# Ten row buffers instead of six, and the first group's result gathers in one burst, in a two-layer gated block with a mixture of experts

## The chip, the cores and the metric

The kernel runs on one core of one Trainium2 chip. The metric is the device time of one execution in microseconds. The engines are named as the profile names them: PE is the matrix engine (TensorE), PEld its weight loads, DVE the vector engine, ACT the scalar engine, POOL the GpSimd engine, SP the sync engine that issues plain DMAs.

## The reference, cut to what matters

`x` is (2, 1024, 256), taken as 2048 tokens in 16 tiles of 128. Four updates follow each other:

```python
x = x + tanh(g_xattn[0]) * attention(layernorm(x), ctx)      # 64 context keys
x = x + tanh(g_ffn[0])   * moe(layernorm(x))                 # 16 experts, the best 2 of each token
x = x + tanh(g_xattn[1]) * (layernorm(x) @ W1.T + mean(ctx) @ W2.T + b)
x = x + tanh(g_ffn[1])   * ffn(layernorm(x))                 # 256 -> 1024 -> 1024 -> 1024 -> 256

def moe(x):                                                  # plus x itself
    scores = softmax(x @ gate_w);  w, idx = top_k(scores, 2);  w = w / sum(w)
    h = silu(x @ w1[e]) * (x @ w3[e])                        # per chosen expert e, 256 -> 128
    y = sum over the chosen e of w_e * (h @ w2[e])           # 128 -> 256
```

## The kernel before, in words

The tokens form four groups of four tiles. The kernel has three stages. First comes the attention and the routing. Then comes a **block loop**: the 4096 pairs of token and expert are sorted by expert into 47 blocks of 128 rows (`NBLK`), and the loop works through one block after the other. Last come the four feed-forward groups (`ffn`), which are nearly all matmuls.

In the block loop the engines do this for block `i`, each engine in its own fixed order and with semaphores between them:

- **POOL** gathers the 128 rows of block `i` from `xb_dram` by an indirect DMA (L659) into a row buffer. `NXG` buffers are used in turn, so gather `i` waits until PE has turned the rows of block `i - NXG` (semaphore `b_tx`).
- **PE** in step `i` turns the rows of block `i + 2` by a matmul with the identity (`turns`, L1848; the hidden rows of an earlier block with it, L1851), multiplies block `i` by the expert's two first matrices (`gate_up`, L1611 to L1613), and block `i - 4` by its last matrix (`down`, the same lines).
- **ACT** copies the turned rows (L1503), applies SiLU (L1507) and copies the result to `yb` (L1517). **DVE** makes the low halves of the turned rows (`low(i + 2)`, L1017) and the product (`product(i)`, L1133). **SP** stores `yb` to `ys_dram` (L477).

The first feed-forward group needs its input as soon as the loop ends, so its preparation is woven into the loop. For the group's four tiles `j`: POOL gathers the tokens' two expert results back from `ys_dram` (`gather_rows`, L640, eight gathers, at POOL steps `Y_AT`), after it has read four counts (`stored`) that say how many stores must have landed. DVE adds them to `X` (`ADD_AT`) and takes statistics (`STAT_AT`). From here on the steps run in two halves `q` of two tiles. POOL makes a root (`ROOT2_AT`), PE turns `X` (`TURN3_AT`, L1894), ACT and DVE split it in a high and a low part (`HIGH3_AT`, `LOW3_AT`), POOL adds a context row to `X` (`ROW_AT`, L648, after PE's turn), PE multiplies by `W1` (`PART_AT`), DVE adds the product and takes the statistics of the sum (`X3_AT` and the step behind it), POOL makes the next root (`ROOT3_AT`, L588), DVE normalises (`NORM_AT`), PE turns again (`TURN4_AT`), ACT and DVE split again (`HIGH4_AT`, `LOW4_AT`). Every number in these tables is the step `i` of the engine that does the work, and the work stands at the end of that step. On POOL it stands behind gather `i` and ahead of gather `i + 1`.

The feed-forward weights come as 44 panels of 256 KB. The first `NRAW` of them are loaded during the loop (SP, L375), the rest behind it. DVE rounds panels 0 to 7 within the loop (L1138), ACT the others (`round_panels`, L1529).

## Time and profile before

| what | us |
|---|---|
| median of 3 runs | 496.26 (494.42 to 496.59) |
| profiled execution, its own time | 495.52 |
| its span, first to last instruction | 493.2 |
| first row gather on POOL | 61.43 |
| first matmul of the feed-forward stage | 151.87 |
| PE busy | 474.9 (96%) |
| DVE, ACT, POOL busy | 313.5, 217.3, 147.9 |
| mean granted PE clock | 0.992 |

Matmuls of one chain overlap in the profile, so "PE busy" counts the time in which at least one was under way. Below, T(n) is the start of the matmul that turns the rows of block `n` (the rows "PE L1848"); step `i` of PE begins with T(i + 2). Positions are microseconds from the start of the span.

### The profile page before, as it was taken

The numbers are of one execution on the slowest core, as the hardware profiler recorded it, in microseconds if no ns is written. First come the engines' busy times: TensorE is split into PE (matmuls) and PEld (weight loads), VectorE is DVE, ScalarE is ACT, GpSimd is POOL, SyncE is SP. The second block draws the span as 40 slices with busy tenths as digits, with TensorE's granted clock in tenths as the row PEclk, the third lists the DMA queues.
The fourth block names the chain that finished last, engine by engine and source line by source line (L and its number), as shares of the span: only waits on it lengthen the run. The fifth ranks groups of instructions, "written<-read, shape, count | busy, mean of one in ns | idle before, by whom it ended". The sixth has DMA issues, their size and how long they took to land.

```text
span 493.2 us, 7860 instructions
## 1 busy us (share of the span) xinstructions
PE 474.9 (96%) x2754; PEld 409.4 (83%) x2754; DVE 313.5 (64%) x850; ACT 217.3 (44%) x444; POOL 147.9 (30%) x154
## 2 busy tenths in 40 slices
PE   8979999978998999999999999999999999999996
PEld 8868889977996788888878888987888898888886
DVE  4988989947775775575468647356964735554523
ACT  4679937756576955313362212245121124512110
POOL 1777677767822412010531201062120101000000
PEclk9999999999899999999999999999999999999999
DMA  8977536987635584211311320041121002022101
GB/s 287 370 268 253 169 97 171 316 269 225 193 112 182 181 275 163 86 41 46 116 56 43 91 59 2 0 129 48 59 85 45 1 1 85 23 64 78 30 1 50
DMA packets 34481, 58.82 MB, mean 119 GB/s; under 512 B 4545, under 2 KB 18369, under 8 KB 34370
## 3 DMA queue, kind: packets, MB, share of 16 engines
q1 hardware_dynamic: 29776, 47.12, 29.4%
q0 software_dynamic: 3840, 10.49, 7.5%
q10 hardware_dynamic: 818, 0.61, 0.4%
q8 instruction: 25, 0.41, 0.4%
q14 instruction: 22, 0.18, 0.1%
HBM read 47.85 MB, written 14.42 MB: 126 GB/s over the span
## 4 chain that ended last, share of the span: by engine, by line
PE 75%; DMA 5%; POOL 4%; DVE 2%; issue 2%; ACT 1%; POOLq 0%
PE bank L2036 24%; PE bank L2037 24%; PE bank L2005 6%; PE bank L2008 6%; PE bank L2069 3%; PE bank L2068 3%; PE bank L1611 2%; DMA y_first<-ys_dram,slots 2%; PE bank L1612 2%; PE bank L1613 2%; POOL xg L659 2%; DMA xg<-xb_dram,perm 2%; POOL xg_more L659 1%; PE bank L1848 1%; DMA ys_dram<-yb 1%
## 5 line engine op out<-in xcount | busy, mean ns | idle before, releaser
L1585 ACT ACTIVATE sg<-bank,colv 128x512 f32<-128x512 f32 x64 | 44.1, 690 | 176.6 <-PE bank L2037 176.6
L2036 PE MATMUL bank<-Ah,Wr 128*128 128x512 f32 x256 | 100.2, 391 | 0.0
L2036 PE MATMUL bank<-Bh,Wr 128*128 128x512 f32 x256 | 99.9, 390 | 0.0
L2037 PE MATMUL bank<-Al,Wr 128*128 128x512 f32 x256 | 99.7, 390 | 0.0
L2037 PE MATMUL bank<-Bl,Wr 128*128 128x512 f32 x256 | 99.7, 389 | 0.0
L2036 PEld LDWEIGHTS bank<-Ah,Wr 128*128 128x128 f32 x256 | 48.0, 188 | 11.1 <-DVE Al L1298 0.8
L2037 PEld LDWEIGHTS bank<-Bl,Wr 128*128 128x128 f32 x256 | 48.1, 188 | 9.8
L2036 PEld LDWEIGHTS bank<-Bh,Wr 128*128 128x128 f32 x256 | 48.1, 188 | 9.8
L2037 PEld LDWEIGHTS bank<-Al,Wr 128*128 128x128 f32 x256 | 48.1, 188 | 9.7
L1311 DVE CAST Ah<-sg 128x512 fp32r<-128x512 f32 x32 | 13.6, 426 | 60.1 <-ACT sg L1585 60.1
L1611 PE MATMUL bank<-EL,turned 128*128 (+1 forms) x133 | 41.9, 315 | 0.3 <-ACT yb L1517 0.3
L583 POOL TENSOR_TENSOR rstd<-veps,mhalf 128x4 f32<-128x4 f32 x6 | 8.4, 1400 | 107.9 <-DVE veps L760 61.1
L1571 ACT ACTIVATE sg<-bank,colv 128x512 f32<-128x512 f32 x32 | 22.1, 690 | 38.1 <-PE bank L2008 37.5
L1294 DVE SCALAR_TENSOR_TENSOR sg<-bank,colv,sg 128x512 f32<-128x512 f32 x32 | 24.0, 751 | 22.9 <-ACT sg L1571 22.6
L1613 PE MATMUL bank<-EH,turned 128*128 (+1 forms) x133 | 38.0, 286 | 0.0
L1612 PE MATMUL bank<-EH,turned 128*128 (+1 forms) x133 | 38.0, 286 | 0.0
L1311 DVE CAST Bh<-sg 128x512 fp32r<-128x512 f32 x32 | 13.6, 426 | 37.9 <-ACT sg L1585 37.9
L2005 PE MATMUL bank<-xTh,Wr 128*128 128x512 f32 x96 | 37.7, 393 | 0.0
L2008 PE MATMUL bank<-xTl,Wr 128*128 128x512 f32 x96 | 37.6, 392 | 0.0
L659 POOL DMA_INDIRECT xg<-xb_dram,perm x32 | 31.7, 991 | 9.2 <-issue 7.1
L1017 DVE TENSOR_TENSOR turned<-bank,turned 128x384 fp32r<-128x384 f32 (+1 forms) x47 | 24.8, 527 | 10.1 <-ACT turned L1503 9.9
L2069 PE MATMUL bank<-Wr,Al 128*128 128x256 f32 x128 | 30.9, 283 | 0.0
(295 smaller groups left out, 1025.6 us busy)
## 6 DMA issues: line engine op xcount, KB each, us to landing
Wraw<-panels SPq DMA_DIRECT2D x44, 256.0 KB, 4.1
stage<-panels SPq DMA_DIRECT2D x44, 256.0 KB, 2.7
ES<-experts SPq DMA_DIRECT2D x16, 384.0 KB, 5.3
ys_dram<-yb SPq DMA_DIRECT2D x47, 128.0 KB
ys_dram<-x SPq DMA_DIRECT2D x1, 1920.0 KB, 8.3
X<-x SPq DMA_DIRECT2D x3, 512.0 KB, 7.1
xb_dram<-xb SPq DMA_DIRECT2D x3, 512.0 KB, 4.7
out<-outb SPq DMA_DIRECT2D x3, 512.0 KB, 3.3
```

Source lines behind the costliest of these rows:

```text
L659: eng.indirect_dma_start(out=rows, out_offset=None, in_=xb_dram, in_offset=bass.IndirectOffsetOnAxis(ap=perm[:, i:i + 1], axis=0)).then_in ...
L1017: eng.tensor_tensor(low_[:, w], bank_t[b][:, w], high_[:, w].bitcast(F32), ALU.subtract).then_inc(b_xl, 1)
L1311: own(eng.tensor_copy(h[0][:, m, :], sg[:, r, :]))
L1585: eng.activation(sg[:, (8 * layer + m) % 3, :], bank[m % 4][:, :], ACT.Gelu, scale=colv[:, c + m:c + m + 1]).then_inc(f_act[m], 1)
L1611: mm(dst, lhs[0], rhs[1], start=first, stop=False)
L1612: mm(dst, lhs[1], rhs[0], start=False, stop=False)
L1613: return mm(dst, lhs[0], rhs[0], start=False, stop=last)
L2005: mm(dst, w[:, u, k, :], x_high[:, k, :], start=k == 0, stop=False)
L2008: ins = mm(dst, w[:, u, k, :], x_low[:, k, :], start=False, stop=k == DK - 1 and not general)
L2036: mm(bank[m % 4][:, :], Wr[:, base:base + P], h[0][:, k, :], start=k == 0, stop=False)
L2037: ins = mm(bank[m % 4][:, :], Wr[:, base:base + P], h[1][:, k, :], start=False, stop=k == FK - 1 and not general)
L2069: ins = mm(dst, hA[1][:, k, j * P:(j + 1) * P], w, start=False, stop=k == FK - 1)
```

## The change

Four things are edited. The row buffers grow from six to ten; the four new ones (`xg_new`) lie where panels 14 and 15 will come. So only 14 panels are loaded within the loop, and panels 14 and 15 come first of those behind it; ACT's rounding of them moves accordingly. The eight result gathers of the first group, which stood behind POOL's row gathers 28 to 38, all stand behind row gather 31. And the tables of the group's other steps are set anew.

```diff
-NRAW = 16
+NRAW = 14
-FIRST_PAN = NRAW + (3 * 4 * 4 * 256) // (4 * 512)
+FIRST_PAN = 16 + (3 * 4 * 4 * 256) // (4 * 512)
-Y_AT = (28, 29, 31, 32, 34, 35, 37, 38)
-ROOT2_AT, ROW_AT, ROOT3_AT = (37, 45), (38, 45), (44, 46)
-ADD_AT, STAT_AT = (25, 28, 31, 36), (26, 29, 33, 37)
-TURN3_AT, HIGH3_AT, LOW3_AT, PART_AT, X3_AT = (30, 37), (31, 38), (32, 39), (33, 40), (34, 41)
-NORM_AT, TURN4_AT, HIGH4_AT, LOW4_AT = (43, 45), (44, 47), (45, 48), (46, 48)
+Y_AT = (31, 31, 31, 31, 31, 31, 31, 31)
+ROOT2_AT, ROW_AT, ROOT3_AT = (34, 38), (35, 39), (40, 44)
+ADD_AT, STAT_AT = (26, 28, 30, 32), (27, 29, 31, 33)
+TURN3_AT, HIGH3_AT, LOW3_AT, PART_AT, X3_AT = (30, 36), (31, 37), (32, 38), (33, 39), (34, 40)
+NORM_AT, TURN4_AT, HIGH4_AT, LOW4_AT = (42, 45), (43, 46), (44, 47), (45, 47)
-NXG = 6
+NXG, NXG_OLD = 10, 6
...
-        put = over(w_off + 4 * NRAW * PANEL, e_off)
+        xg_new = nc.alloc_sbuf_tensor_at("xg_new", [P, NXG - NXG_OLD, D], F32, offset=w_off + 4 * PANEL * NRAW)
+        put = over(w_off + 4 * 16 * PANEL, e_off)
...
-            b = (i + NXG - 1) % NXG
-            return (xg[:, b, :] if b < 4 else xg_more[:, b - 4, :]), dma_xg[b], 16 * (i // NXG + 1)
+            b = (i + NXG_OLD - 1) % NXG
+            rows = xg[:, b, :] if b < 4 else xg_more[:, b - 4, :] if b < NXG_OLD else xg_new[:, b - NXG_OLD, :]
+            return rows, dma_xg[b], 16 * (i // NXG + 1)
...
-                if i in Y_AT:
-                    gather_rows(0, [Y_AT.index(i)])
+                gather_rows(0, [n for n in range(TOPK * TG) if Y_AT[n] == i])
...
-                    if g == 0:
+                    if g == 0 and (m == 0 or m > 2):
                         round_panels(1)
...
-                            round_panels(3 if m else 2)
+                            round_panels(3)
```

The tables set the order on POOL. Here is POOL's queue before, from the four counts on. `xg` and `xg_more` are row gathers, `y_first` the result gathers, `rstd` the roots, `X<-X,crow` the added context row.

```order
L668 TENSOR_LOAD stored
L668 ISA x2
L640 DMA y_first_177<-ys_dram,slots 128x256
L659 DMA xg_more<-xb_dram,perm 128x256
L640 DMA y_first_178<-ys_dram,slots 128x256
L659 DMA xg_more<-xb_dram,perm 128x256
L659 DMA xg<-xb_dram,perm 128x256
L640 DMA y_first_177<-ys_dram,slots 128x256
L659 DMA xg<-xb_dram,perm 128x256
```

Result gathers and row gathers alternate; the counts stand between row gathers 28 and 29. The same place of the changed kernel:

```order
L661 DMA xg_new<-xb_dram,perm 128x256
L670 TENSOR_LOAD stored
L670 ISA x2
L642 DMA y_first_178<-ys_dram,slots 128x256
L642 DMA y_first_179<-ys_dram,slots 128x256
L642 DMA y_first_178<-ys_dram,slots 128x256
L642 DMA y_first_179<-ys_dram,slots 128x256
L642 DMA y_first_178<-ys_dram,slots 128x256
L642 DMA y_first_179<-ys_dram,slots 128x256
L642 DMA y_first_178<-ys_dram,slots 128x256
L642 DMA y_first_179<-ys_dram,slots 128x256
L661 DMA xg_new<-xb_dram,perm 128x256 x3
```

The counts (four loads, one of them shown) now stand behind row gather 31, and all eight result gathers stand between row gathers 31 and 32. Further down, before, POOL's last instructions of the loop, from row gather 39 on:

```order
L659 DMA xg<-xb_dram,perm 128x256 x2
L659 DMA xg_more<-xb_dram,perm 128x256 x2
L659 DMA xg<-xb_dram,perm 128x256 x2
L588 TENSOR_TENSOR rstd<-veps,mhalf 128x2
L659 DMA xg<-xb_dram,perm 128x256
L588 TENSOR_TENSOR rstd<-veps,mhalf 128x2
L648 TENSOR_TENSOR X<-X,crow 128x512
L659 DMA xg<-xb_dram,perm 128x256
L588 TENSOR_TENSOR rstd<-veps,mhalf 128x2
```

The second half's row addition stands ahead of row gather 46 alone, and its last root behind all row gathers. In the changed kernel, from row gather 36 on:

```order
L661 DMA xg<-xb_dram,perm 128x256 x3
L590 TENSOR_TENSOR rstd<-veps,mhalf 128x2
L661 DMA xg_more<-xb_dram,perm 128x256
L650 TENSOR_TENSOR X<-X,crow 128x512
L661 DMA xg_more<-xb_dram,perm 128x256
L590 TENSOR_TENSOR rstd<-veps,mhalf 128x2
L661 DMA xg_new<-xb_dram,perm 128x256 x4
L590 TENSOR_TENSOR rstd<-veps,mhalf 128x2
L661 DMA xg<-xb_dram,perm 128x256 x2
```

The second half's row addition now stands ahead of row gathers 40 to 46, and its last root ahead of row gathers 45 and 46.

## Rows read from the trace of the kernel before

**Rows 1.** The page, chain that ended last, shares by engine.

```profile
PE 75%; DMA 5%; POOL 4%; DVE 2%; issue 2%; ACT 1%; POOLq 0%
```

**Rows 2.** Windows: stretch and its length, busy us of each engine, PE clock, DMA share, GB/s.

```profile
106.00:112.00 6.00, 2.72 (x16) 2.31 (x15) 1.81 (x5) 1.54 (x4) 4.47 (x6) 0.82 0.79 242
112.00:118.00 6.00, 6.00 (x47) 5.99 (x48) 5.27 (x17) 3.80 (x10) 4.72 (x5) 0.89 0.63 184
118.00:124.00 6.00, 3.96 (x31) 3.64 (x31) 3.52 (x9) 3.25 (x10) 4.65 (x6) 0.96 0.88 283
124.00:130.00 6.00, 6.00 (x42) 6.00 (x42) 3.02 (x10) 2.25 (x7) 5.06 (x5) 0.76 0.38 111
152.00:484.00 332.00, 332.00 (x1620) 277.98 (x1621) 193.33 (x408) 114.10 (x178) 48.90 (x38) 1.00 0.24 73
```

**Rows 3.** Timeline of PE in the block loop: start, us, instruction, [idle before].

```profile
104.47 0.38 PE L1848 MATMUL bank<-ident,xg 128*128 128x128 f32 x2
...
109.08 0.41 PE L1848 MATMUL bank<-ident,xg_more 128*128 128x128 f32 x2 [3.05 <-DMA xg_more<-xb_dram,perm]
...
115.18 0.38 PE L1848 MATMUL bank<-ident,xg 128*128 128x128 f32 x2
117.02 0.38 PE L1848 MATMUL bank<-ident,xg 128*128 128x128 f32 x2
...
123.56 0.58 PE L1611 MATMUL bank<-W1l,xTh_first 128*128 128x256 f32 x1 [2.04 <-DVE xTl_first L1164]
...
126.29 0.63 PE L1848 MATMUL bank<-ident,xg_more 128*128 128x128 f32 x2
```

**Rows 4.** Timeline of PE from T(42) to the first feed-forward matmul.

```profile
135.75 0.38 PE L1848 MATMUL bank<-ident,xg_more 128*128 128x128 f32 x2
...
138.78 0.38 PE L1848 MATMUL bank<-ident,xg 128*128 128x128 f32 x2
140.18 0.38 PE L1848 MATMUL bank<-ident,xg 128*128 128x128 f32 x2
...
142.99 0.38 PE L1848 MATMUL bank<-ident,xg 128*128 128x128 f32 x2
...
149.00 0.66 PE L1894 MATMUL bank<-ident,xn_first 128*128 128x128 f32 x4 [1.12 <-DVE xTl_first L1164]
...
151.87 0.50 PE L2005 MATMUL bank<-xTh_first,Wr 128*128 128x512 f32 x1 [0.47 <-ACT yb L1517]
```

**Rows 5.** Timeline of POOL: the gathers around the counts.

```profile
97.97 1.09 POOL L659 DMA_INDIRECT xg<-xb_dram,perm  x1 [0.30 <-PE bank L1851]
101.65 1.19 POOL L640 DMA_INDIRECT y_first<-ys_dram,slots  x1 [2.60 <-DMA ys_dram<-yb]
103.14 0.95 POOL L659 DMA_INDIRECT xg_more<-xb_dram,perm  x1 [0.30 <-issue]
104.40 0.95 POOL L640 DMA_INDIRECT y_first<-ys_dram,slots  x1 [0.30 <-issue]
```

**Rows 6.** Timeline of POOL at the end of the loop.

```profile
135.59 0.72 POOL L588 TENSOR_TENSOR rstd<-veps,mhalf 128x2 f32<-128x2 f32 x1
136.30 1.29 POOL L648 TENSOR_TENSOR X<-X,crow 128x512 f32<-128x512 f32 x1
137.76 1.02 POOL L659 DMA_INDIRECT xg<-xb_dram,perm  x1 [0.17 <-issue]
```

**Rows 7.** By tile, issue to landing: xg, then xg_more, then y_first.

```profile
DMA to landing us min/median/max: 2.7/2.9/4.9
...
DMA to landing us min/median/max: 2.7/3.9/5.8
...
DMA to landing us min/median/max: 2.9/4.2/5.7
```

**Rows 8.** Timeline of DVE, last instruction of the second half's statistics.

```profile
143.04 0.17 DVE L1159 TENSOR_SCALAR veps<-mv 128x2 f32<-128x2 f32 x1
```

**Rows 9.** Timeline of SP: the panel loads behind the loop.

```profile
154.29 20.34 SPq L375 DMA_DIRECT2D Wraw<-panels  x15
```

More of the change, by code:

```diff
@@ L271, in flamingo_kernel @@
         xg = nc.alloc_sbuf_tensor_at("xg", [P, 4, D], F32, offset=xn_off)
-        xg_more = nc.alloc_sbuf_tensor_at("xg_more", [P, NXG - 4, D], F32, offset=wlo_off - 4 * (NXG - 4) * D)
-        put = over(w_off + 4 * NRAW * PANEL, e_off)
+        xg_more = nc.alloc_sbuf_tensor_at("xg_more", [P, NXG_OLD - 4, D], F32, offset=wlo_off - 4 * (NXG_OLD - 4) * D)
+        xg_new = nc.alloc_sbuf_tensor_at("xg_new", [P, NXG - NXG_OLD, D], F32, offset=w_off + 4 * PANEL * NRAW)
+        put = over(w_off + 4 * 16 * PANEL, e_off)
         y_first = [put(f"y_first{r}", [P, TG, D]) for r in range(TOPK)]
```

## The prediction

> **What bounds the kernel now.** I read the chain that ended last first: PE holds 75% of it [rows 1]. Then the windows: from 152 to 484 us PE is busy in all 332 of 332 us at full clock [rows 2]. The feed-forward stage cannot be shortened by anything in this change, so it shifts with its first matmul, at 151.87 [rows 4]. The question is only when the block loop ends. Within the loop PE loses time in two places above all [rows 2]: 3.05 us before T(29), waiting for a row gather, and 2.04 us before the product with `W1`, waiting for DVE [rows 3]. After each wait the granted clock falls from 2.4 to 1.2 GHz for a while: 0.82 and 0.89 in the two windows of 6 us from 106, which is 3.5 us at half clock and so 1.7 us lost; 0.96 and 0.76 in the two from 118, the same 1.7 us [rows 2]. I use 1.7 us as the price of the clock behind any PE wait of 2 us or more.
>
> POOL is the engine to watch. A gather takes 0.95 us and the next begins 0.30 later, 1.255 us apart (103.14 to 104.40), and the gap is 0.30 too where it is put down to a buffer that comes free [rows 5]. An undisturbed PE step takes 1.40 us (138.78 to 140.18) [rows 4]. So POOL is hardly faster than PE, and it has eight extra gathers to place. Its lead over PE is small: gather 28 is issued at 97.97 and used at 104.47 [rows 3, 5].
>
> **Part 1, ten buffers.** A buffer more lets a gather start earlier only where it waits for a buffer. Before, the gap of such a gather is the same 0.30 as of one that does not wait [rows 5], so POOL goes no faster up to gather 31. Gain 0. What the buffers allow is that gathers 29 to 31 come ahead of the counts. With gather 28 ending at 99.06 and steps of 1.255, they are issued at 99.36, 100.61 and 101.87, the last ending at 102.82. The wait of 2.60 us that POOL had there is gone, since the store it waited for landed before 101.65, and so is PE's wait of 3.05 at T(29): T(31) would now come at 104.47 + 3 x 1.40 = 108.67 and T(32) at 110.07.
>
> **Part 2, the burst.** Ahead of the first result gather stand the four loads of the counts. They were under the wait of 2.60 us, so their cost is between 0 and 2.5; I take 1.2, the middle, since one row bounds it from above and nothing from below. The Trainium skill, "DMA: Bandwidth & Descriptors", section "Latency and other measured facts", gives a floor of about 600 ns for a `tensor_load`; by that the four would cost 2.4 us, which the wait would just have hidden, and the sum would be 1.2 us higher. No row shows the loads themselves.
>
> So the first result gather comes at 104.0 and the eight take 8 x 1.255 = 10.0: row gather 32 is issued at 114.05. Landing takes 2.7 to 5.8 us [rows 7]; in this crowded stretch I take 3.3. T(32) = 117.35 instead of the possible 110.07. This is the wait that takes the place of the one removed: PE stands for some 7 us, in one or two pieces. A first piece comes from DVE: its step 26 now waits for the first two results (issued by 105.3, landed at about 109.4 by the median of 4.2 [rows 7]), and PE's T(31) needs the product behind it. It lies wholly within the wait for gather 32 and costs nothing of its own.
>
> From T(32): T(33) is 1.84 later with X's turning in between (115.18 to 117.02 [rows 3]), plus 1.7 for the clock; T(34), T(35) each 1.40; T(36) 1.40 plus the product with `W1`, 1.63 (135.75 to 138.78 is 3.03 [rows 4]). T(36) = 117.35 + 1.84 + 1.7 + 2.8 + 3.03 = 126.7. Before it was 126.29 [rows 3]. The burst alone is a wash: **+0.4**.
>
> **Part 3, the steps' places on POOL.** POOL works in order, so a step that waits for PE or DVE holds back the row gathers behind it. Before, the second half's waiting steps stood ahead of one gather or none, and POOL was 5 us ahead even with its last gather (issued at 137.76 for T(46) at 142.99 [rows 4, 6]). Now two of them make a loop.
>
> First, `ROW_AT` 39: the row addition waits for PE's turning of X at the end of PE step 36 (time t), then takes 1.46 with the start of the next gather (136.30 to 137.76 [rows 6]), then gather 40 needs 2.9 to land, say 3.0 with the wake-up. T(40) is at t + 4.6. PE needs only T(39) in between and would be there at t + 1.40. Wait **3.2**, plus 1.7 for the clock.
>
> Second, `ROOT3_AT` 44: the root waits for the variance that DVE's step 41 makes. Before, the same work in step 42 ends at 143.04 + 0.17, 3.03 behind T(44) at 140.18 [rows 4, 8]. So here it is ready at T(43) + 3.03; the root takes 0.72 and 0.2 to the next issue [rows 6], gather 45 lands 2.9 later: T(45) = T(43) + 7.0, where PE would be at T(43) + 2.8. Wait **4.2**, plus 1.7 for the clock.
>
> The first half's steps are mild: its row addition waits for PE's first turning, done at T(33) = 120.9 at the latest, so gather 36 is issued at 122.4, lands at 125.3 and is wanted at 126.7. `ROOT2_AT` 38 waits for the variance of DVE's step 33; at T(35) + 3.03, and 0.5 more for the addition ahead of it (an estimate), that is 127.2; with 0.9 for the root and 2.9 for the landing gather 39 is there at 131.0, wanted at 126.7 + 2.8 + 1.40 + 0.44 = 131.3. Cost 0, with margins of 1.4 and 0.3 us.
>
> T(36) to T(46), before: 142.99 - 126.29 = 16.70. After: ten steps of 1.40, the turning of X 0.7 (0.44 in the first half, and the difference of 16.70 to ten steps and the product leaves up to 1.07), the product 1.63, the last turning's first half moved in at 0.5 (four matmuls of the same kind), 0.3 for the first half's variance that PE's second turning waits for: 17.1. With 3.2 + 1.7 + 4.2 + 1.7 it is 27.9. Difference **+11.2**.
>
> **Part 4, the tail.** Before, T(46) to the first feed-forward matmul is 151.87 - 142.99 = 8.88, with a wait of 1.12 before the last turning [rows 4]. The 0.5 has moved out of it, and with both last turnings a step or more earlier I let 0.7 of the waits go: **-1.2**. Bounds: 0 and -2.
>
> **Part 5, the panels.** Two loads fewer in the loop take 0.5 MB out of a stretch where the DMA share is 0.63 to 0.88 [rows 2]; the gathers may land a little sooner, which is in the bounds. Behind the loop, panel 14 takes the place of 16 as the first of the burst that began at 154.29, 2.4 us behind the first feed-forward matmul [rows 4, 9], and ACT wants it in the round `m` = 3 in which it rounded 16 before. The load and the want both move with the loop's end. Cost 0; if a panel were late, PE would stop in its second layer.
>
> **Sum.** 0.4 + 11.2 - 1.2 = +10.4 on the profiled execution's own 495.52 us (span 493.2): 505.9. That execution is 0.7 below the median of the runs shown, 496.26, and within their spread, so I leave it: 505.9.
>
> Bounds. Low: counts 0 (-1.2), the three landings at 2.7 (-1.2), two of the three new clock prices absent (-3.4): 500.1. High: counts 2.5 (+1.3), the landings at 4.9 to 5.8 (+2.5, +1.9, +1.9), tail without gain (+1.2): 514.7. I do not expect all of one side together.
>
> The Trainium skill, "DMA: Bandwidth & Descriptors", section "Anatomy of one DMA — SWDGE (gpsimd) path", fits a DMA of this queue as 2.0 us plus its bytes by 436 per ns; for 128 KB that is an estimate of 2.3 us, and three landings by it would make the sum about 2.2 us smaller. The trace's least is 2.7 [rows 7], so the trace does not agree and its rows stand.
>
> **The rivals.**
> A, heavier: the same waits with landings of 4.9 to 5.8 us, as the slowest ones of before. For it: DMA share 0.79 and 0.88 in the crowded windows [rows 2]. Against: later in the loop it is 0.38, and the two waits of part 3 lie there. Time 505.9 + 2.5 + 1.9 + 1.9 = 512.
> B, one loop missing: the wait behind `ROW_AT` or the one behind `ROOT3_AT` is hidden because POOL or PE is elsewhere than I placed it. 505.9 - 4.9 to 5.9 = 500 to 501.
> C, no change: neither loop costs anything, the burst is a wash and the tail gains. 495.5 + 0.4 + 0.3 - 1.2 + 0.5 (the moved turning) = 495.5. It would need the wait for the variance to end before POOL comes to it, which its distance of two steps (2.8 us against 3.03 + 0.9 + 2.9) excludes unless PE is held by something else there.
> D, faster: the burst fits too. From gather 32's landing ahead of 110.07, PE keeps its pace, and the 3.05 and 2.04 us of waits with 1.7 each of clock go, and 1.2 of the tail: 495.5 - 9.7 = 486; with both loops of part 3 it would still be 497. For it: POOL's wait of 2.60 is gone and DMA has less to do. Against: eight gathers would have to pass in the 4 us from 102.8, 0.5 us each, and none took less than 0.95 [rows 5]. That is the point from which it decides.
> That the change does not do what it says is excluded by POOL's order, which shows the burst and the two steps.
>
> **How the numbers follow.** Forecast as worked out 0.68; A 0.12; B 0.10; C 0.05; D 0.05, of which half at 486. The range 500.5 to 511.5 holds most of the forecast's spread, half of B and most of A. A measurement of this kernel tells 0.5%, 2.5 us, from no change: faster (below 493.8) 0.05, same 0.06, slower (above 498.7) 0.89.
>
> **What would show it.** In the profile after: eight result gathers in a row on POOL from about 104, 10 us long; a PE wait for a row gather that ends near 117; T(36) within 1.5 us of 126.3; a PE wait of about 3 us before T(40) and one of about 4 us before T(45), both put down to a row gather; POOL idle behind gather 39 until PE's turning, and behind gather 44 until DVE's variance; four stretches of half clock behind them instead of two (the first may be split); the first feed-forward matmul near 162.3, and from there the same time to the end. It is wrong if PE's waits before T(40) and T(45) are missing, if T(32) comes at 110 to 113, or if PE stands within the feed-forward stage.

## The result and the profile after

The changed kernel took 507.62 us (median of 7 runs, 506.04 to 512.58), the kernel before beside it 496.38 (7 runs, 494.42 to 496.71). The ratio of the executions is 1.0246, with a 95% interval of 1.0217 to 1.0275: slower. By the two medians alone the change costs 11.2 us, a ratio of 1.0226. The forecast was 505.9, with a range of 500.5 to 511.5.

The profiled execution of the changed kernel was the longest of its seven, 512.58 us (span 510.3). Its page, cut:

```profile
span 510.3 us, 7864 instructions
...
PE 77%; DMA 3%; POOL 2%; DVE 2%; ACT 2%; issue 1%; POOLq 0%
```

PE's share of the chain is 77%, with 75% in [rows 1]: a PE that runs at half clock counts as busy too. From the first feed-forward matmul on nothing has changed: 341.4 us to the end of the span, as before, and PE busy in every microsecond at full clock, as in [rows 2]. The windows answer to the rest of [rows 2]:

```profile
106.00:112.00 6.00, 6.00 (x53) 5.95 (x52) 3.74 (x10) 4.67 (x13) 4.62 (x5) 1.00 0.98 289
112.00:118.00 6.00, 3.40 (x22) 2.81 (x20) 4.33 (x12) 2.35 (x7) 4.48 (x6) 0.83 0.86 281
118.00:124.00 6.00, 3.05 (x15) 3.08 (x16) 2.17 (x9) 0.99 (x3) 4.28 (x5) 0.50 0.43 118
124.00:130.00 6.00, 6.00 (x43) 5.86 (x41) 4.13 (x12) 3.78 (x11) 4.28 (x4) 0.81 0.50 156
130.00:136.00 6.00, 5.88 (x51) 5.68 (x50) 5.56 (x19) 3.37 (x10) 1.74 (x2) 1.00 0.57 167
136.00:142.00 6.00, 2.85 (x20) 2.68 (x19) 0.95 (x3) 1.97 (x5) 4.94 (x5) 0.82 0.28 87
142.00:148.00 6.00, 6.00 (x36) 6.00 (x34) 2.62 (x6) 1.97 (x6) 1.89 (x2) 0.61 0.38 112
148.00:154.00 6.00, 4.06 (x35) 3.86 (x33) 4.95 (x16) 3.87 (x10) 1.26 (x2) 1.00 0.20 67
154.00:160.00 6.00, 3.65 (x20) 3.69 (x21) 0.85 (x2) 1.67 (x4) 1.42 (x2) 0.75 0.17 49
...
170.00:500.00 330.00, 330.00 (x1608) 276.29 (x1607) 193.28 (x408) 114.05 (x178) 47.87 (x38) 1.00 0.24 74
```

The granted clock (the number ahead of the last two) dips three times: from 112 to 130, from 136 to 148 and from 154. In the windows from 112, 118, 136, 148 and 154 PE is idle for a third to a half. The timeline of PE names them. The first lines are the burst's place and answer to [rows 3], the last ones to [rows 4]:

```profile
112.93 0.38 PE L1849 MATMUL bank<-ident,xg_new 128*128 128x128 f32 x2
115.29 0.33 PE L1852 MATMUL bank<-ident,bh 128*128 128x128 f32 x1 [1.98 <-DVE bh L1134]
120.95 0.66 PE L1849 MATMUL bank<-ident,xg_new 128*128 128x128 f32 x2 [3.57 <-DMA xg_new<-xb_dram,perm]
124.39 0.64 PE L1849 MATMUL bank<-ident,xg_new 128*128 128x128 f32 x2
126.64 0.38 PE L1849 MATMUL bank<-ident,xg_new 128*128 128x128 f32 x2
...
131.07 0.38 PE L1849 MATMUL bank<-ident,xg 128*128 128x128 f32 x2
...
136.05 0.38 PE L1849 MATMUL bank<-ident,xg_more 128*128 128x128 f32 x2
140.76 0.66 PE L1849 MATMUL bank<-ident,xg_more 128*128 128x128 f32 x2 [3.15 <-DMA xg_more<-xb_dram,perm]
143.35 0.63 PE L1849 MATMUL bank<-ident,xg_new 128*128 128x128 f32 x2
147.70 0.38 PE L1849 MATMUL bank<-ident,xg_new 128*128 128x128 f32 x2
...
156.34 0.41 PE L1849 MATMUL bank<-ident,xg 128*128 128x128 f32 x2 [4.28 <-DMA xg<-xb_dram,perm]
159.26 0.63 PE L1849 MATMUL bank<-ident,xg 128*128 128x128 f32 x2
...
168.92 0.50 PE L2006 MATMUL bank<-xTh_first,Wr 128*128 128x512 f32 x1 [0.47 <-ACT yb L1518]
```

These are T(31), the turning of hidden rows that belongs to it (step 29), T(32), T(33), T(34), T(36), T(39), T(40), T(41), T(42), T(45), T(46) and the first feed-forward matmul. POOL's side of the three waits, in order:

```profile
106.16 0.95 POOL L661 DMA_INDIRECT xg_new<-xb_dram,perm  x1 [0.30 <-issue]
107.41 1.02 POOL L642 DMA_INDIRECT y_first<-ys_dram,slots  x1 [0.30 <-issue]
...
117.68 0.94 POOL L661 DMA_INDIRECT xg_new<-xb_dram,perm  x1 [0.30 <-issue]
...
136.31 1.29 POOL L650 TENSOR_TENSOR X<-X,crow 128x512 f32<-128x512 f32 x1 [2.47 <-PE bank L1895]
137.75 0.97 POOL L661 DMA_INDIRECT xg_more<-xb_dram,perm  x1 [0.16 <-issue]
...
152.54 0.72 POOL L590 TENSOR_TENSOR rstd<-veps,mhalf 128x2 f32<-128x2 f32 x1 [8.12 <-DVE veps L1160]
153.45 1.02 POOL L661 DMA_INDIRECT xg<-xb_dram,perm  x1 [0.19 <-issue]
```

Between row gather 31 (106.16) and row gather 32 (117.68) stand the eight result gathers, and T(32) comes 3.27 us behind the issue of 32. PE stands for the heap in two pieces: 1.98 us for DVE's `bh`, then 3.57 us for row gather 32. The granted clock is down already between the two (1.00 from 113 to 115, 0.75 from 115 to 117, 0.50 from 117 to 119). The row addition waits 2.47 us for PE's turning of X, and row gather 40 goes out behind it. The root waits 8.12 us for DVE's variance, and row gather 45 goes out behind it. Each time PE's wait ends 2.9 to 3.3 us behind the issue.

One thing must be taken off before times are compared. In this execution the block loop began 4.1 us later, T(0) at 68.34 against 64.21, though the instructions ahead of it are the same. PE was busy in only 3.79 of the 6 us from 18 (5.84 before), and the six behind it ran at half clock:

```profile
18.00:24.00 6.00, 3.79 (x33) 2.96 (x31) 5.79 (x22) 3.85 (x12) 4.58 (x6) 0.99 0.56 187
24.00:30.00 6.00, 6.00 (x25) 5.44 (x25) 5.72 (x29) 2.81 (x11) 5.32 (x7) 0.50 0.98 387
```

The other six times lie between 506.0 and 508.1, so they hardly carry all of it, but only this execution was traced. So I measure stages from T(0). In microseconds, for the one traced execution of each kernel:

| kernel | T(0) | T(0) to T(36) | T(36) to T(46) | T(46) to feed-forward | sum of the three |
|---|---|---|---|---|---|
| before | 64.21 | 62.08 | 16.70 | 8.88 | 87.66 |
| after | 68.34 | 62.73 | 28.19 | 9.66 | 100.58 |
| row addition late | 67.55 | 62.49 | 23.29 | 10.24 | 96.02 |
| last root late | 64.71 | 62.79 | 21.96 | 8.99 | 93.74 |
| both late | 64.55 | 63.12 | 17.64 | 8.97 | 89.73 |
| buffers alone | 64.64 | 61.55 | 16.85 | 8.88 | 87.28 |
| results one by one | 65.03 | 57.06 | 27.57 | 8.87 | 93.50 |
| the same, two at 30 | 64.22 | 57.13 | 20.85 | 8.87 | 86.85 |
| clock held, first try | 64.62 | 64.02 | 29.72 | 8.98 | 102.72 |
| clock held (sized) | 67.34 | 60.70 | 24.92 | 8.98 | 94.60 |
| two, then as before | 64.79 | 57.47 | 19.28 | 8.88 | 85.63 |
| X read later | 64.59 | 56.27 | 22.10 | 8.88 | 87.25 |
| two, then as before, again | 64.52 | 57.64 | 17.51 | 8.93 | 84.08 |

In the two rows with 27.57 and 20.85 the product with `W1` falls into the second stretch (1.63 us, as worked out from [rows 4]); their first stretch is shorter by as much for that reason alone. From the first feed-forward matmul to the end all take 341.3 to 341.6 us but two: the late last root 342.9 and the sized clock filling 343.0. In these two the clock fell once more as that stage began (0.72 from 158 to 164 with the late last root). The sized filling:

```profile
162.00:168.00 6.00, 6.00 (x19) 4.67 (x20) 1.07 (x2) 1.71 (x3) 0.02 (x1) 0.72 0.56 161
```

So 1.5 and 1.7 us of what their three stages gain is lost again behind them. Of the 17.1 us between the two profiled executions, 4.1 lie ahead of the loop, 0.65 before T(36), 11.5 between T(36) and T(46), 0.8 in the tail.

### The profile page after: what moved, and what is told of

Its sections match the earlier page's. It is cut to its first block, busy times and chain, and to the rows that moved or that the text cites. A ratio compares the mean times of both kernels' runs of the same rounds, so it can differ in the third digit from the quotient of the medians.

```text
span 510.3 us, 7864 instructions
## 1 busy us (share of the span) xinstructions
PE 482.9 (95%) x2754; PEld 416.7 (82%) x2754; DVE 316.7 (62%) x850; ACT 217.9 (43%) x444; POOL 147.1 (29%) x154
## 4 chain that ended last, share of the span: by engine, by line
PE 77%; DMA 3%; POOL 2%; DVE 2%; ACT 2%; issue 1%; POOLq 0%
PE bank L2037 23%; PE bank L2038 23%; PE bank L2006 6%; PE bank L2009 6%; PE bank L1612 3%; PE bank L2070 3%; PE bank L2069 3%; PE bank L1613 3%; PE bank L1614 3%; PE bank L1849 2%; POOL y_first L642 2%; DMA xg_new<-xb_dram,perm 1%; PE bank L1852 1%; DMA ys_dram<-yb 1%; PE bank L1895 1%
## 5 line engine op out<-in xcount | busy, mean ns | idle before, releaser
L2037 PEld LDWEIGHTS bank<-Ah,Wr 128*128 128x128 f32 x256 | 48.1, 188 | 11.2 <-DVE Al L1299 0.8
L1612 PE MATMUL bank<-EL,turned 128*128 (+1 forms) x133 | 43.8, 330 | 0.9 <-DVE turned L1018 0.7
L1613 PE MATMUL bank<-EH,turned 128*128 (+1 forms) x133 | 39.7, 298 | 0.0
L1614 PE MATMUL bank<-EH,turned 128*128 (+1 forms) x133 | 39.6, 298 | 0.0
L1504 ACT ACTIVATE turned<-bank 128x384 fp32r<-128x384 f32 (+1 forms) x47 | 22.3, 474 | 22.0 <-PE bank L1852 19.9
```

The source lines that it names most:

```text
L1612: mm(dst, lhs[0], rhs[1], start=first, stop=False)
L1613: mm(dst, lhs[1], rhs[0], start=False, stop=False)
L1614: return mm(dst, lhs[0], rhs[0], start=False, stop=last)
L2037: mm(bank[m % 4][:, :], Wr[:, base:base + P], h[0][:, k, :], start=k == 0, stop=False)
```

## The experiments

Theory: the loss is two loops, each a waiting step on POOL ahead of the row gathers that PE needs next, with a fall of the clock behind each; the burst is nearly a wash. Rivals: the burst itself, the DMA engines, or the buffers and panels carry part of it.

### The two loops, one at a time

```diff
-ROOT2_AT, ROW_AT, ROOT3_AT = (34, 38), (35, 39), (40, 44)
+ROOT2_AT, ROW_AT, ROOT3_AT = (34, 38), (35, 44), (40, 44)
```

> The changed kernel with one number changed: the second half's row addition stands behind POOL's row gather 44 instead of 39. Theory (POOL's order makes a loop): the wait of PE for row gather 40 (3.15 us in the changed kernel's trace) and the half clock behind it (2.5 us) go, the wait of about 4.3 us before T(45) stays: some 5.6 us less than the changed kernel's 507.6, about 502. Rival (POOL is simply behind with its gathers, its idle times are only where it would have waited anyway): the wait comes back at T(41) or T(42), and the time stays within 1.5 us of 507.6.

Measured: 505.56 us (503.01 to 508.31, 4 runs), ratio 1.0174 (1.0111 to 1.0236). The expected 502 did not come: the median is 2.1 us below the change, and the four times lie in two pairs, 503.0 and 503.9, 507.2 and 508.3. The traced one is 507.17, and its loop began 3.3 us late. In the stages, T(36) to T(46) fell by 4.90 us and the tail grew by 0.58, and PE no longer stands before T(40). The other wait stands as it was:

```profile
149.89 0.66 PE L1849 MATMUL bank<-ident,xg 128*128 128x128 f32 x2 [4.24 <-DMA xg<-xb_dram,perm]
```

```diff
-ROOT2_AT, ROW_AT, ROOT3_AT = (34, 38), (35, 39), (40, 44)
+ROOT2_AT, ROW_AT, ROOT3_AT = (34, 38), (35, 39), (40, 46)
```

> The changed kernel with one number changed: the second half's last root stands behind the last row gather, 46, instead of behind 44. Theory: the wait of PE before T(45) (4.28 us) and the clock behind it (1.7 us) go, the one before T(40) stays: about 501.6. POOL idles behind its last gather instead, where nobody waits. Rival (POOL is behind, or the root is late for the last turning): T(45) waits as before or the tail from T(46) to the first feed-forward matmul grows by as much, and the time stays near 507.6.

Measured: 503.52 us (501.88 to 504.1, 4 runs), ratio 1.0134 (1.008 to 1.0187). The median is 4.1 us below the change, where 6 were expected. T(36) to T(46) fell by 6.23 and the tail by 0.67, but the feed-forward stage took 1.5 more, so the trace gains 5.3 in all from T(0). Of the 6.23, 1.1 is a shorter loss behind T(40) (T(40) to T(42) is 5.83, 6.94 in the change). Here the wait before T(40) is the one that stays:

```profile
137.24 0.41 PE L1849 MATMUL bank<-ident,xg_more 128*128 128x128 f32 x2 [3.16 <-DMA xg_more<-xb_dram,perm]
```

So each wait belongs to its own step on POOL. Both edits together leave the burst, the buffers and the panels as the change has them:

```diff
-ROOT2_AT, ROW_AT, ROOT3_AT = (34, 38), (35, 39), (40, 44)
+ROOT2_AT, ROW_AT, ROOT3_AT = (34, 38), (35, 44), (40, 46)
```

> Both numbers changed, the rest as in the changed kernel: ten buffers, the burst behind row gather 31, the tables. Theory: the two effects add, and only the burst is left: T(36) at the place of before within 1 us, T(46) 1 to 2 us later, tail 0.5 to 1 us shorter; about 497, the same as before. A small new wait at T(41) of up to 1 us, since the first half's last root behind gather 40 waits for the variance. Rival (the burst itself costs more than a wash, because the clock stays low longer behind its 7 us): 499 to 501.

Measured: 497.96 us (496.61 to 501.95, 10 runs), ratio 1.0038 (1.0 to 1.0077). T(36) to T(46) is 17.64, 10.55 less than with both loops. With the tail, 11.24 less; the single edits give 4.32 and 6.90, together 11.22. So the two effects add. What is left of the change costs 1.04 us before T(36), 0.94 behind it, 0.09 in the tail, 2.1 in all by the traces and 0.4% by the times, with an interval that begins at no difference. The expected shorter tail (0.5 to 1 us) did not come. PE's waits for rows behind T(36) are under 1 us each in it; those of the burst stay (2.68 and 2.18 us).

### The buffers and panels alone

The tables of before, with ten buffers and 14 panels:

```diff
-Y_AT = (31, 31, 31, 31, 31, 31, 31, 31)
+Y_AT = (28, 29, 31, 32, 34, 35, 37, 38)
...
```

(all the other tables of steps as in the kernel before, too)

> The kernel before with ten buffers and 14 early panels, all step tables as before. Theory: POOL issues a gather each 1.255 us whether or not it waits for a buffer, so the six buffers cost nothing: within 1 us of before, with the waits of 3.05 us before T(29) and of 2.0 us at the product with W1 in their places. Rival (the buffers let POOL get ahead of PE): the wait before T(29) shrinks to under 1.5 us and the time falls by 2 to 4 us. Panels 14 and 15 behind the loop: no wait of PE in the feed-forward stage by the theory; if they cost, PE shows one there.

Measured: 494.89 us (493.99 to 498.8, 12 runs), ratio 0.9978 (0.9952 to 1.0003), no difference that can be told. POOL still stands 3.74 us for the stored results ahead of row gather 29. The expected waits in their old places did not come. PE was 2.4 us later at T(28) (42.62 us behind T(0), 40.26 before) and so met row gather 29 with a wait of only 0.42 us, and T(29) came at the same distance from T(0) (44.59, 44.87 before). In place of the one wait of 3.05 us [rows 3] stand six of 0.35 to 0.74 us from T(29) to T(39), 3.2 us together, and the one before the product is 1.56 us. The view of waits sums those for two of the three row tiles over the whole loop (total us, times, longest):

```profile
PE bank L1849 <- DMA xg_more<-xb_dram,perm: 2.8, 4, 1.1
PE bank L1849 <- DMA xg_new<-xb_dram,perm: 1.6, 4, 0.6
```

The 1.1 is a wait before T(20), ahead of all the result gathers. The clock stays at 1.00 in every window of 6 us from 106 to 160, where before it fell to 0.82 and 0.76 [rows 2]. Still T(0) to T(46) is only 0.4 us shorter. That fits a pace that POOL sets: its row gathers 29, 36 and 46 go out 1.1, 1.3 and 1.7 us later behind T(0) than before. It is argued from this one trace and was not tried by itself.

### The price of the clock

Idle matmuls on the identity ahead of T(31), T(32), T(40) and T(45), into a bank whose values are then written over:

```diff
+FILL_CLOCK = {31: 14, 32: 28, 40: 24, 45: 34}
...
                 for _ in range(n):
                     mm(dst[:, 0:P], ident[:, :], ident[:, :], start=True, stop=True)
...
+                if n in FILL_CLOCK:
+                    keep_clock(bank_t[b], FILL_CLOCK[n])
```

> The changed kernel with idle matmuls (identity by identity, 128 columns, about 0.11 us each) put on PE ahead of its four waits: 14 before the turning of block 31, 28 before 32, 24 before 40, 34 before 45. They fill the waits without lengthening them much. Theory (behind each wait PE runs at 1.2 GHz, priced at 2.45, 2.5 and 1.7 to 2.4 us in the changed kernel's trace): the granted clock stays at or near 1.00 through the loop and the time falls by 5 to 7 us, to about 501.5. Rival (the steps behind a wait are slow because ACT, DVE and the gathers are late too, not because of the clock): the clock is up and the time stays within 1.5 us of 507.6.

Measured: 511.85 us (511.12 to 512.71, 4 runs), ratio 1.0317 (1.0275 to 1.0359): slower than the change itself. The trace says why. I had taken 0.11 us for one such matmul; 28 of them ahead of T(32) took 6.42, 0.23 each, in twice as many records:

```profile
114.16 6.42 PE L1620 MATMUL bank<-ident 128*128 128x128 f32 x56
120.42 0.38 PE L1852 MATMUL bank<-ident,xg_new 128*128 128x128 f32 x2
```

The filling was longer than the waits, so this run does not price the clock. With half as many:

```diff
-FILL_CLOCK = {31: 14, 32: 28, 40: 24, 45: 34}
+FILL_CLOCK = {31: 6, 32: 13, 40: 12, 45: 16}
```

> The same fill of idle matmuls in the changed kernel, at their measured 0.235 us each: 6, 13, 12 and 16 of them, 1.4, 3.1, 2.8 and 3.8 us, each below the wait that it fills. Theory (the clock behind the waits costs about 6.5 us): granted clock near 1.00, T(33) to T(34) and T(41) to T(42) back at 1.40 and 3.03, 500.5 to 502.5. Rival (the clock costs nothing, the waits absorb it): the clock is up and the time stays within 1.5 us of 507.6.

Measured: 504.82 us (503.52 to 507.2, 4 runs), ratio 1.0179 (1.0135 to 1.0224), 2.8 us under the change by the medians and 6.0 by the traces, from T(0) to the feed-forward stage. The expected 500.5 to 502.5 did not come, nor the rival's "within 1.5 us of 507.6". The clock is 1.00 in every window of 6 us from 106 to 160, and T(32) comes at the same distance from T(0) (52.25 against 52.61). T(32) to T(33) takes 1.84 in place of 3.44, and T(33) to T(34) 1.40 in place of 2.25:

```profile
119.59 0.38 PE L1852 MATMUL bank<-ident,xg_new 128*128 128x128 f32 x2
121.43 0.38 PE L1852 MATMUL bank<-ident,xg_new 128*128 128x128 f32 x2
122.83 0.38 PE L1852 MATMUL bank<-ident,xg_new 128*128 128x128 f32 x2
```

So the clock costs 2.45 us behind the first wait, and 0.78 of it comes back as other small waits before T(36) (5.21 in place of 4.43 from T(34)). Behind T(40) the trace gains 2.1, behind T(45) 1.0 and in the tail 0.7. Price up to the feed-forward stage: 1.7 + 2.1 + 1.7 = 5.5 us. But in this execution the clock fell as the feed-forward stage began, which takes 1.7 back, and of the 6.0 us only 4.3 are left. The four times agree: 503.5 and 503.6 with a mean clock of 0.999 and 0.998, 506.0 and 507.2 with 0.992. So holding the clock through all three waits is worth 3 to 4 us by the times, 5.5 by the stages.

### Results spread instead of heaped

If the heap and the loops are the loss, the buffers should pay with the results one behind each row gather and every waiting step behind its input. First try, one result each at 30 to 37 (here and in the next edits the tables of the second layer's last steps, `NORM_AT` to `LOW4_AT`, are left out of the diff; they are those of the kernel before):

```diff
-Y_AT = (31, 31, 31, 31, 31, 31, 31, 31)
+Y_AT = (30, 31, 32, 33, 34, 35, 36, 37)
-ROOT2_AT, ROW_AT, ROOT3_AT = (34, 38), (35, 39), (40, 44)
+ROOT2_AT, ROW_AT, ROOT3_AT = (37, 43), (38, 45), (43, 46)
-ADD_AT, STAT_AT = (26, 28, 30, 32), (27, 29, 31, 33)
+ADD_AT, STAT_AT = (29, 31, 34, 37), (30, 32, 35, 38)
-TURN3_AT, HIGH3_AT, LOW3_AT, PART_AT, X3_AT = (30, 36), (31, 37), (32, 38), (33, 39), (34, 40)
+TURN3_AT, HIGH3_AT, LOW3_AT, PART_AT, X3_AT = (33, 38), (34, 39), (35, 40), (36, 41), (37, 42)
```

> Ten buffers and 14 early panels, but the eight result gathers alternate with row gathers, behind 30 to 37, and no step that waits for PE or DVE stands less than about four gathers' time behind what it waits for. Theory (PE's waits come from POOL's order and from its total of 55 gathers at 1.255 us): no PE wait above 1.5 us at a row gather, several below; PE's clock stays up; T(46) near 139.5 to 141 instead of 142.99, the tail as before (8.9): 493 to 495. Rival (the alternation costs as much as the burst, since POOL has no lead at all): T(46) at 143 or later, 496 or more.

Measured: 499.46 us (496.26 to 505.28, 12 runs), ratio 1.0054 (1.0022 to 1.0086). The expectation failed in two places. Row gather 37, issued at 121.14, landed 5.86 us later, the slowest of this trace, and PE stood 3.47 us for it. And my own tables had a fault: PE's second turning at step 38 and DVE's statistics at step 38 had no step between them, so PE stood 2.88 us for the variance; two roots behind row gather 43 waited 6.09 us for the same variance and held row gather 44 back. The two waits of PE:

```profile
127.14 0.41 PE L1849 MATMUL bank<-ident,xg 128*128 128x128 f32 x2 [3.47 <-DMA xg<-xb_dram,perm]
138.79 1.12 PE L1895 MATMUL bank<-ident,X 128*128 128x128 f32 x4 [2.88 <-DVE veps L1160]
```

The stretch up to T(36) is 57.06, though, 5.0 us shorter than before, of which 1.63 is the moved product. With a step more between each pair, and two results behind row gather 30 (the new lines only):

```diff
+Y_AT = (30, 30, 31, 32, 33, 34, 35, 36)
+ROOT2_AT, ROW_AT, ROOT3_AT = (36, 43), (37, 44), (43, 46)
+ADD_AT, STAT_AT = (28, 30, 32, 35), (29, 31, 33, 36)
+TURN3_AT, HIGH3_AT, LOW3_AT, PART_AT, X3_AT = (31, 38), (32, 39), (33, 40), (34, 41), (35, 42)
```

> As the run with the alternating result gathers, with two corrections from its trace: no turning on PE stands in the same step as the variance it waits for (it waited 2.9 us there), and each step of POOL that waits stands at least six steps behind what it waits for (a root held row gather 44 back for 6.1 us of POOL). Result gathers behind 30, 30, 31 to 36. Theory (a waiting step on POOL costs PE nothing from a distance of five to six steps on): no POOL wait for DVE or PE that a PE wait for a row gather follows; T(46) minus T(0) 75.5 to 77.5 us against 78.8 before; 493 to 495. Rival (POOL's total of 55 gathers sets the pace, whatever the distances): T(46) minus T(0) stays at 78 to 80 and the time at 496 or above.

Measured: 494.88 us (492.96 to 497.66, 12 runs), ratio 0.9983 (0.9959 to 1.0006), no difference that can be told. The clock is 1.00 throughout, and PE's seven waits for two of the row tiles are short, but they add up to 6.1 us, 5.2 of it in five waits from T(31) to T(37):

```profile
PE bank L1849 <- DMA xg_new<-xb_dram,perm: 3.1, 4, 1.1
PE bank L1849 <- DMA xg<-xb_dram,perm: 3.0, 3, 1.6
```

T(0) to T(46) is 77.98, 0.5 above what I expected and 0.8 below the kernel before; the time is in the expected range. From the first result gather to the last row gather POOL stood 0.79 us for a root and otherwise had its gaps of 0.3 us. So up to T(37) it sets the pace: row gathers 31 to 36, each with a result gather between, are 2.5 us apart, and PE needs 1.40 for an undisturbed step. Third, with the last two results at 37 and 38, and the tables of before for all the rest but DVE's additions and the statistics behind them:

```diff
+Y_AT = (30, 30, 31, 32, 34, 35, 37, 38)
+ROOT2_AT, ROW_AT, ROOT3_AT = (37, 45), (38, 45), (44, 46)
+ADD_AT, STAT_AT = (28, 29, 32, 36), (29, 30, 33, 37)
+TURN3_AT, HIGH3_AT, LOW3_AT, PART_AT, X3_AT = (30, 37), (31, 38), (32, 39), (33, 40), (34, 41)
```

> Two result gathers behind row gather 30, the rest at the places of the kernel before (31, 32, 34, 35, 37, 38), with the second half's steps on POOL at the places of before as well (37/45, 38/45, 44/46); ten buffers. In the trace of the kernel with Y_AT 30 to 36, T(46) - T(0) was 77.98 with 3.0 and 3.1 us of PE waits for row gathers in 7 small pieces; in that with ten buffers and before's tables it was 78.40 with 1.6 + 1.1 us of waits for the second product's operand. Theory (POOL's 1.255 us for each of its gathers sets the pace of this stretch, wherever the result gathers stand, as long as none stands in a heap and no waiting step stands ahead of several row gathers): T(46) - T(0) 77.5 to 78.5, granted clock 1.00 throughout, time 494 to 495.5, ratio 0.996 to 1.000. Rival (the small waits for rows come from the closeness of the last five result gathers, and the product's wait from DVE's place, so that both go): T(46) - T(0) 75.5 to 76.5 and the time 492 to 493.5, ratio 0.992 to 0.996. Other side: the two gathers at 30 open a wait of over 2 us before T(31) and the clock falls behind it: 496.5 to 498.

Measured: 492.86 us (491.67 to 497.89, 12 runs), ratio 0.9946 (0.9915 to 0.9978). T(0) to T(46) is 76.75, between the two expectations, and the time is the rival's: the small waits could be had back in part. The same kernel once more, to tell it from chance:

> The same kernel as the one with the result gathers at 30, 30, 31, 32, 34, 35, 37, 38 that was measured at 492.86 (ratio 0.9946, 0.9915 to 0.9978), once more, beside the one with DVE's read moved. If the gain over the kernel before is real, the ratio is 0.992 to 0.997 again; if it was chance, 0.998 to 1.001.

Measured: 492.34 us (490.84 to 497.34, 12 runs), ratio 0.9929 (0.9893 to 0.9965). It is faster than the kernel before, by 0.5 and 0.7% in two measurements. The second one's trace has a wait of 2.50 us before T(31) with the clock at 0.94 and 0.78 in the two windows from 106, and is still shorter (T(0) to T(46) 75.15), so two traces of one kernel differ by more than some of the terms here. The first one's clock had fallen early in the loop:

```profile
70.00:76.00 6.00, 5.25 (x52) 4.98 (x50) 3.58 (x18) 1.72 (x5) 4.48 (x6) 0.77 0.39 109
```

PE was 2.1 us later at T(18) for it (27.77 us behind T(0), 25.67 before, 25.72 in the second measurement). A late PE has less to wait for, so the short waits below are in part chance. POOL and PE around the counts, first measurement:

```profile
104.28 0.94 POOL L642 DMA_INDIRECT y_first<-ys_dram,slots  x1 [2.50 <-DMA ys_dram<-yb]
...
106.90 0.95 POOL L661 DMA_INDIRECT xg_new<-xb_dram,perm  x1 [0.31 <-issue]
```

```profile
111.66 0.41 PE L1849 MATMUL bank<-ident,xg_new 128*128 128x128 f32 x2 [0.69 <-DMA xg_new<-xb_dram,perm]
114.34 0.41 PE L1849 MATMUL bank<-ident,xg_new 128*128 128x128 f32 x2 [1.10 <-DMA xg_new<-xb_dram,perm]
...
129.65 0.41 PE L1849 MATMUL bank<-ident,xg_more 128*128 128x128 f32 x2 [1.74 <-DVE turned L1018]
```

POOL stands 2.50 us for the store as before [rows 5], but row gathers 29 and 30 are out already, and PE waits 0.69 before T(31) (2.50 in the second measurement) in place of 3.05 before T(29) [rows 3]. What both measurements share is another thing: the wait of 2.04 us before the product [rows 3], with the fall of the clock, is gone. T(35) to T(36) takes 2.87 and 3.03 us, 6.37 before, which is the greater part of the gain. The edit moved DVE's additions as well as the gathers; which of the two did it was not tried.

Last, the wait of 1.74 us before T(39). DVE stood at 124.1 for the row addition on POOL, in order to read X:

```diff
-TURN3_AT, HIGH3_AT, LOW3_AT, PART_AT, X3_AT = (30, 37), (31, 38), (32, 39), (33, 40), (34, 41)
+TURN3_AT, HIGH3_AT, LOW3_AT, PART_AT, X3_AT = (30, 37), (31, 38), (32, 39), (33, 40), (36, 41)
```

> The kernel with the result gathers at 30, 30, 31, 32, 34, 35, 37, 38, and DVE's read of X's first half (X3_AT) at step 36 in place of 34. In the trace without this edit DVE stood 2.33 us from 124.1 for the addition on POOL, which stands behind the last result gather (issued at 124.14, addition ending at 126.40), and PE stood 1.74 us before T(39) for DVE. Theory (that chain is real: POOL's addition, DVE, PE): the wait of 1.74 is gone, T(46) - T(0) falls from 76.75 to 75.0 to 75.8, and the time by 1.0 to 1.7 us against the same kernel without the edit. Rival (POOL's total sets the pace: row gathers 39 and 40 would only be waited for instead, or PE waits later): T(46) - T(0) 76.5 or more, and no difference between the two kernels (within 0.5 us).

Measured: 494.44 us (493.08 to 498.42, 12 runs), ratio 0.9963 (0.9935 to 0.9991), 2.1 above the same kernel without the edit, beside which it ran. The theory fell. The rival's bound held (T(0) to T(46) is 78.37), its "no difference" did not. PE now stands for row gather 39 instead, and then for the variance that the edit made late:

```profile
127.26 0.41 PE L1849 MATMUL bank<-ident,xg_more 128*128 128x128 f32 x2 [2.05 <-DMA xg_more<-xb_dram,perm]
130.59 1.12 PE L1895 MATMUL bank<-ident,X 128*128 128x128 f32 x4 [1.20 <-DVE veps L1160]
```

with the clock down behind them:

```profile
124.00:130.00 6.00, 3.35 (x23) 2.88 (x21) 4.00 (x11) 2.49 (x7) 4.62 (x6) 0.84 0.46 144
130.00:136.00 6.00, 5.41 (x30) 5.41 (x31) 3.73 (x11) 2.30 (x6) 5.28 (x7) 0.59 0.43 131
```

## Why the prediction was right, point by point

The mechanism was right. By the medians the sum was 0.8 us low (+10.4 forecast, +11.2 measured). By the traces, from T(0), it was 2.5 low (+12.9). Several terms were off and partly cancelled. To set the profile after against the forecast's clock I take off 4.25 us, the lateness of T(28) (108.72 against 104.47).

- **Part 1, buffers 0.** Right. Row gather 31 was issued at 106.16 - 4.25 = 101.91, forecast 101.87, and the buffers alone make no difference that can be told. But it is not shown that they "allow" gathers 29 to 31 ahead of the counts. Gather 31 would have to wait for T(25) with six buffers, and in the change the turning of block 25 had ended 1.25 us before gather 31 was issued; gathers 28 to 30 had 1.4 us. By the trace, six buffers would have done.
- **Part 2, the counts at 1.2 us.** Mis-sized: 0. The first result gather begins 0.30 us behind row gather 31, the gap of any two gathers, with the four loads in between. By the floor of about 600 ns for each in the Trainium skill ("DMA: Bandwidth & Descriptors", section "Latency and other measured facts") the four would have cost an estimated 2.4 us; this trace does not agree.
- **Part 2, the burst.** The eight took 10.27 (107.41 to 117.68; forecast 10.0), T(32) came 3.27 behind the issue of gather 32 (3.3), at 116.7 (117.35). PE stood 1.98 + 3.57 us (some 7, in one or two pieces, the first for DVE). The clock behind it was mis-sized: 3.44 + 2.25 for two steps against 1.84 + 1.40, so 2.45, where I had 1.7. T(36) came at 126.8 (126.7): the two errors, 0.65 early and 0.75 late, cancelled, which is luck. The burst as a wash, +0.4, was +0.65 in the change. With the loops undone the rest cost 2.1, so it was under-priced. Which part of the burst makes the 0.94 us behind T(36) was not tried.
- **Part 3, the row addition.** PE waited 3.15 before T(40) (3.2). The clock price was 1.19 + 1.32 = 2.51 behind it, read from T(40) to T(42) (2.59 and 4.35 against 1.40 and 3.03, the 3.03 with the product), forecast 1.7. Undoing it alone gave 4.90 in T(36) to T(46); forecast 3.2 + 1.7 = 4.9. That they are equal is luck: the wait and the clock measured 5.66, part of it came back (0.36 of it as a wait before T(41)), and the tail grew by 0.58.
- **Part 3, the last root.** PE waited 4.28 before T(45) (4.2). Its clock price was 1.0 in the loop and 0.7 in the tail, 1.7 as forecast. Undoing it gave 6.23 + 0.67 = 6.9; forecast 5.9. The 1.0 more is the shorter loss behind T(40) in that run. T(36) to T(46) took 28.19 (27.9).
- **Part 3, the first half.** Cost 0 was right: POOL's addition waited 1.60 us there, its root 2.18, and no PE wait at T(36) follows, but one of some 0.3 before T(39) (T(38) to T(39) is 2.17, a step is 1.40 and the turning of X 0.44).
- **Part 4, the tail at -1.2.** This step failed: 9.66 against 8.88, +0.8. Of the 2.0 us of error 0.7 is the third clock price, which I had counted in the loop alone. The other 1.3 is the gain itself. With the root late the tail is 8.99, and 8.97 with both steps late, so the earlier turnings gave nothing. Instead of the 1.12 us ahead of the last turning [rows 4] PE stands 0.82 for DVE's `xn_first` and 0.69 for DVE's `turned`.
- **Part 5, panels 0.** Right: 341.4 us from the first feed-forward matmul to the end of the span, as before, and the same kernel with 14 panels and the old order is no slower.
- **The rivals.** A (landings of 4.9 to 5.8 us) did not come in the change: PE went on 3.27, 3.0 and 2.9 us behind the issues. A landing of 5.86 us did make a wait of 3.47 in the kernel with the results one by one. A's own time, 512, also lay above the range that I said would hold most of it. B (one loop missing) was tried as experiment: 505.56 and 503.52, above the 500 to 501 that I gave it. I gave 4.9 to 5.9 us for one loop; the medians say 2.1 and 4.1, the three stages 4.6 and 6.8, the whole from T(0) 4.6 and 5.3. C and D are excluded by the trace. D's condition (eight gathers in 4 us) is where the change fails: they took 10.27.

The question that the forecast left open was whether the buffers can pay at all. A kernel with ten buffers is faster by about 3 us, if two results come behind row gather 30 and the others stand spread as before, and every waiting step on POOL keeps the place that it had. That it needs the ten buffers is not shown. In the second measurement of it no row gather from 10 on was issued less than 1.4 us behind the turning that would have freed its buffer among six; in the first, with its late PE, a few would have waited up to 0.6 us. The same tables with six buffers were not run.

## What to carry to other kernels

On an engine that works in order, a step that waits for another engine delays every transfer queued behind it: place it behind the transfers that the other engine needs next, and count the loop (its input's time, its own time, the landing) against the lead that the transfers have. A buffer more can start a transfer earlier only where the transfer waits for a buffer; look for that in the trace first. In the kernel before every buffer had been free for 1.4 us or more when its row gather was issued, even where the profile puts POOL's gap down to PE. A heap of other transfers is a wait too, of its number times their pace. When a wait is moved, look in the trace for the one that takes its place, as in the change itself and in the last edit here.

## What the runs showed of the hardware

- One indirect gather every 1.25 us on POOL in most cases (in each trace 8 to 16 of some 43 steps took 1.3 us or more, commonly up to 1.56), whatever it gathers, and with four count loads in the gap of 0.30 us or not.
- The price of a wait is more than its length. With PE waits of 3.57 (and 1.98 ahead of it), 3.15 and 4.28 us the clock fell to 1.2 GHz and cost 2.45, 2.51 and 1.7 us. But in the first measurement of the fastest kernel it stayed at 1.00 from T(31) to the feed-forward stage, through eight waits of 0.2 to 1.7 us, 6.7 us in all. In the same trace it had fallen early in the loop (0.77 from 70 to 76), where the longest wait was 0.75 us, before T(5).
- Waits of one length did not always do the same. PE stood 2.04 us before the product in the kernel before and 2.05 before T(39) in the kernel with X read later, and the clock fell behind both (0.76, 0.59). In the kernel with the sized filling PE stood 2.05 us for DVE's `bh` and the clock stayed at 1.00. What decides it these runs do not show.
- A matmul of the float32 identity on itself, 128 columns, takes 0.23 us at full clock and leaves two records.
- Three of the profiled executions (the change, the late row addition, the sized filling) show the loop begun 3.1 to 4.1 us late, with the same instructions ahead of it; the others lie within 0.8. In the first two the clock was low ahead of the loop (0.50 and 0.55 from 24 to 30), in the third it was at 1.00. What sets the lateness was not looked into. It is why stages were measured from T(0).
